# A Haar mixer with q and v fused, and an output projection split by k, in a post-norm layer on eight cores

## The diff under test

`mixer` lays q's and v's levels side by side in shared buffers and runs each forward level once over both (2,048, 1,024 and 512 elements) instead of once for each; the products and the inverse levels keep their sizes, and one resource `rc` stands for all of it. `wout_group(0)` first issues k = 0 to 6 of blocks 0 to 4 into five banks, then k = 7 of each, then blocks 5 to 7 whole; the output projection rotates over six banks (0 to 3, 6, 7) instead of four. The weight slots of the output projection wait for the buffers that they overlap, pair by pair, instead of for all of them.

```diff
@@ -385,42 +379,40 @@
         return v[:, :, 0:blk // 2], v[:, :, blk // 2:blk]
 
     def mixer(c):
-        s1q, d1q = v16(o_s1q, 1024), v16(o_d1q, 1024)
-        s2q, d2q = v16(o_s2q, 512), v16(o_d2q, 512)
-        s3q, d3q = v16(o_s3q, 256), v16(o_d3q, 256)
-        s1v, d1v = v16(o_s1v, 1024), v16(o_d1v, 1024)
-        s2v, d2v = v16(o_s2v, 512), v16(o_d2v, 512)
-        s3v, d3v = v16(o_s3v, 256), v16(o_d3v, 256)
-        r_cq, r_cv = r_cqp[0], r_cvp[0]
-        for (src, res_s, lv1) in ((qt, r_qt, (s1q, d1q)), (vt, r_vt, (s1v, d1v))):
-            e, o = _halves(src, 8)
-            r_dst = r_cq if src is qt else r_cv
-            tt(lv1[0].rearrange("p (b i) -> p b i", i=4), e, o, ALU.add, [res_s], [r_dst])
-            tt(lv1[1].rearrange("p (b i) -> p b i", i=4), e, o, ALU.subtract, [res_s], [r_dst])
-        stt(d1q, d1q, cons[:, 2:3], d1v, ALU.mult, ALU.mult, [r_cq, r_cv, r_consts], [r_cq])
-        for (s1, s2, d2, rr_) in ((s1q, s2q, d2q, r_cq), (s1v, s2v, d2v, r_cv)):
-            e, o = _halves(s1, 4)
-            tt(s2.rearrange("p (b i) -> p b i", i=2), e, o, ALU.add, [rr_], [rr_])
-            tt(d2.rearrange("p (b i) -> p b i", i=2), e, o, ALU.subtract, [rr_], [rr_])
-        stt(d2q, d2q, al3[:, c, 2:3], d2v, ALU.mult, ALU.mult, [r_cq, r_cv, r_alpha], [r_cq])
-        for (s2, s3, d3, rr_) in ((s2q, s3q, d3q, r_cq), (s2v, s3v, d3v, r_cv)):
-            e, o = _halves(s2, 2)
-            tt(s3.rearrange("p (b i) -> p b i", i=1), e, o, ALU.add, [rr_], [rr_])
-            tt(d3.rearrange("p (b i) -> p b i", i=1), e, o, ALU.subtract, [rr_], [rr_])
-        stt(s3q, s3q, al3[:, c, 0:1], s3v, ALU.mult, ALU.mult, [r_cq, r_cv, r_alpha], [r_cq])
-        stt(d3q, d3q, al3[:, c, 1:2], d3v, ALU.mult, ALU.mult, [r_cq, r_cv, r_alpha], [r_cq])
-        a2 = s2v
+        qv = v16(o_qt, 2 * TOK)
+        s1, d1 = v16(o_s1, 2048), v16(o_d1, 2048)
+        s2, d2 = v16(o_s2, 1024), v16(o_d2, 1024)
+        s3, d3 = v16(o_s3, 512), v16(o_d3, 512)
+        d1q, d1v = d1[:, 0:1024], d1[:, 1024:2048]
+        d2q, d2v = d2[:, 0:512], d2[:, 512:1024]
+        s3q, s3v = s3[:, 0:256], s3[:, 256:512]
+        d3q, d3v = d3[:, 0:256], d3[:, 256:512]
+        rc = r_cqp[0]
+        e, o = _halves(qv, 8)
+        tt(s1.rearrange("p (b i) -> p b i", i=4), e, o, ALU.add, [r_qt, r_vt], [rc])
+        tt(d1.rearrange("p (b i) -> p b i", i=4), e, o, ALU.subtract, [r_qt, r_vt], [rc])
+        stt(d1q, d1q, cons[:, 2:3], d1v, ALU.mult, ALU.mult, [rc, r_consts], [rc])
+        e, o = _halves(s1, 4)
+        tt(s2.rearrange("p (b i) -> p b i", i=2), e, o, ALU.add, [rc], [rc])
+        tt(d2.rearrange("p (b i) -> p b i", i=2), e, o, ALU.subtract, [rc], [rc])
+        stt(d2q, d2q, al3[:, c, 2:3], d2v, ALU.mult, ALU.mult, [rc, r_alpha], [rc])
+        e, o = _halves(s2, 2)
+        tt(s3.rearrange("p (b i) -> p b i", i=1), e, o, ALU.add, [rc], [rc])
+        tt(d3.rearrange("p (b i) -> p b i", i=1), e, o, ALU.subtract, [rc], [rc])
+        stt(s3q, s3q, al3[:, c, 0:1], s3v, ALU.mult, ALU.mult, [rc, r_alpha], [rc])
+        stt(d3q, d3q, al3[:, c, 1:2], d3v, ALU.mult, ALU.mult, [rc, r_alpha], [rc])
+        a2 = s2[:, 512:1024]
         a2e, a2o = _halves(a2, 2)
-        tt(a2e, s3q.rearrange("p (b i) -> p b i", i=1), d3q.rearrange("p (b i) -> p b i", i=1), ALU.add, [r_cq], [r_cv])
-        tt(a2o, s3q.rearrange("p (b i) -> p b i", i=1), d3q.rearrange("p (b i) -> p b i", i=1), ALU.subtract, [r_cq], [r_cv])
-        a1 = s1q
+        tt(a2e, s3q.rearrange("p (b i) -> p b i", i=1), d3q.rearrange("p (b i) -> p b i", i=1), ALU.add, [rc], [rc])
+        tt(a2o, s3q.rearrange("p (b i) -> p b i", i=1), d3q.rearrange("p (b i) -> p b i", i=1), ALU.subtract, [rc], [rc])
+        a1 = s1[:, 0:1024]
         a1e, a1o = _halves(a1, 4)
-        tt(a1e, a2.rearrange("p (b i) -> p b i", i=2), d2q.rearrange("p (b i) -> p b i", i=2), ALU.add, [r_cv, r_cq], [r_cq])
-        tt(a1o, a2.rearrange("p (b i) -> p b i", i=2), d2q.rearrange("p (b i) -> p b i", i=2), ALU.subtract, [r_cv, r_cq], [r_cq])
+        tt(a1e, a2.rearrange("p (b i) -> p b i", i=2), d2q.rearrange("p (b i) -> p b i", i=2), ALU.add, [rc], [rc])
+        tt(a1o, a2.rearrange("p (b i) -> p b i", i=2), d2q.rearrange("p (b i) -> p b i", i=2), ALU.subtract, [rc], [rc])
         mslice = mix[:, c * TOK:(c + 1) * TOK]
         me, mo = _halves(mslice, 8)
-        tt(me, a1.rearrange("p (b i) -> p b i", i=4), d1q.rearrange("p (b i) -> p b i", i=4), ALU.add, [r_cq], [r_mixc[c]])
-        tt(mo, a1.rearrange("p (b i) -> p b i", i=4), d1q.rearrange("p (b i) -> p b i", i=4), ALU.subtract, [r_cq], [r_mixc[c]])
+        tt(me, a1.rearrange("p (b i) -> p b i", i=4), d1q.rearrange("p (b i) -> p b i", i=4), ALU.add, [rc], [r_mixc[c]])
+        tt(mo, a1.rearrange("p (b i) -> p b i", i=4), d1q.rearrange("p (b i) -> p b i", i=4), ALU.subtract, [rc], [r_mixc[c]])
 
     for c in range(NCH):
         wap, wres = stream_slab(wq_d[c])
@@ -437,7 +429,9 @@
 
 
     wo_slot = [0]
-    r_woslot = [_Res().inherit(r_qt, r_vt, *r_cqp, *r_cvp) for _ in range(6)]
+    r_woslot = [_Res().inherit(r_qt), _Res().inherit(r_qt),
+                _Res().inherit(r_vt), _Res().inherit(r_vt),
+                _Res().inherit(*r_cqp), _Res().inherit(*r_cqp)]
     r_ybfp = [_Res().inherit(*r_cqp, *r_cvp), _Res().inherit(*r_cqp, *r_cvp)]
     r_ysq = _Res().inherit(*r_wstbf)
     E_OFF = [S0 + 77824, S0 + 79872, o_wstbf, o_wstbf + 2048, o_wstbf + 4096]
@@ -469,35 +463,62 @@
     r_etmp = [_Res().inherit(*r_cvp) for _ in range(6)]
     etmp_rr = [0]
 
+    WBANKS = [0, 1, 2, 3, 6, 7]
+    wout_rr = [0]
+
+    def _wout_mm(g, oc, bank, wbf, wres, ks, start, stop):
+        parts = []
+        for k in ks:
+            parts.append((
+                lambda e, bank=bank, k=k, g=g, wbf=wbf, s=start, st=stop, ks=ks: e.matmul(
+                    pb[bank], wbf[:, 128 * k:128 * (k + 1)],
+                    mix[:, k * TOK + g * TG: k * TOK + (g + 1) * TG],
+                    start=(s and k == ks[0]), stop=(st and k == ks[-1])),
+                (wres, r_mixc[k]), (r_pb[bank],)))
+        P.op("tensor", "pe", 1, *parts)
+
+    def _wout_tail(g, oc, bank, ybfp):
+        es_ = etmp_rr[0] % 6
+        etmp_rr[0] += 1
+        tmp = v32(o_etmp + 2048 * es_, TG)
+        P.op("scalar", "act", 1,
+             (lambda e, bank=bank, tmp=tmp, oc=oc: e.activation(
+                 out=tmp, in_=pb[bank], func=AF.Identity,
+                 bias=bias3[:, oc, 2:3], scale=1.0),
+              (r_pb[bank], r_bias), (r_etmp[es_],)))
+        xsl = v32(o_X + (oc * TOK + g * TG) * 4, TG)
+        ybf_w = [r_ybfp[g % 2]] + (r_wosl_e[2:] if g == 1 else [])
+        tt(ybfp[:, oc * TG:(oc + 1) * TG], tmp, xsl, ALU.add,
+           [r_etmp[es_], rXg[g]], ybf_w)
+        tt(_sq_ap(oc), ybfp[:, oc * TG:(oc + 1) * TG], ybfp[:, oc * TG:(oc + 1) * TG],
+           ALU.mult, [r_ybfp[g % 2]], [r_ysq])
+
     def wout_group(g):
         ybfp = v16(o_ybf + 8192 * (g % 2), NCH * TG)
-        for oc in range(NCH):
-            wbf, wres = wout_slab(g, oc)
-            bank = bank_rr[0] % 4
-            bank_rr[0] += 1
-            parts = []
-            for k in range(8):
-                parts.append((
-                    lambda e, bank=bank, k=k, g=g, wbf=wbf: e.matmul(
-                        pb[bank], wbf[:, 128 * k:128 * (k + 1)],
-                        mix[:, k * TOK + g * TG: k * TOK + (g + 1) * TG],
-                        start=(k == 0), stop=(k == 7)),
-                    (wres, r_mixc[k]), (r_pb[bank],)))
-            P.op("tensor", "pe", 1, *parts)
-            es_ = etmp_rr[0] % 6
-            etmp_rr[0] += 1
-            tmp = v32(o_etmp + 2048 * es_, TG)
-            P.op("scalar", "act", 1,
-                 (lambda e, bank=bank, tmp=tmp, oc=oc: e.activation(
-                     out=tmp, in_=pb[bank], func=AF.Identity,
-                     bias=bias3[:, oc, 2:3], scale=1.0),
-                  (r_pb[bank], r_bias), (r_etmp[es_],)))
-            xsl = v32(o_X + (oc * TOK + g * TG) * 4, TG)
-            ybf_w = [r_ybfp[g % 2]] + (r_wosl_e[2:] if g == 1 else [])
-            tt(ybfp[:, oc * TG:(oc + 1) * TG], tmp, xsl, ALU.add,
-               [r_etmp[es_], rXg[g]], ybf_w)
-            tt(_sq_ap(oc), ybfp[:, oc * TG:(oc + 1) * TG], ybfp[:, oc * TG:(oc + 1) * TG],
-               ALU.mult, [r_ybfp[g % 2]], [r_ysq])
+        if g == 0:
+            info = {}
+            for oc in range(5):
+                wbf, wres = wout_slab(g, oc)
+                bank = WBANKS[oc]
+                info[oc] = (bank, wbf, wres)
+                _wout_mm(g, oc, bank, wbf, wres, list(range(7)), True, False)
+            for oc in range(NCH):
+                if oc < 5:
+                    bank, wbf, wres = info[oc]
+                    _wout_mm(g, oc, bank, wbf, wres, [7], False, True)
+                else:
+                    wbf, wres = wout_slab(g, oc)
+                    bank = WBANKS[5] if oc == 5 else WBANKS[oc - 6]
```

(16 more changed lines are left out.)

## The program it belongs to

```python
# per layer, x is (2, 8192, 1024); shapes of heads: H = 16, Dh = 64
qkv = query @ W_qkv.T + b_qkv
q, v = qkv[..., :D], qkv[..., 2*D:]          # per head, along the tokens
cq, cv = haar_wavedec(q, 3), haar_wavedec(v, 3)
# one level: a = (e + o) / sqrt(2), d = (e - o) / sqrt(2), e/o even/odd tokens
prod = [cq[j] * wq[j] * cv[j] * wv[j] for j in range(3)] + [cq[3] * cv[3]]
a = prod[0]
for d in prod[1:]:
    a = haar_idwt_step(a, d)                 # ((a + d), (a - d)) / sqrt(2), interleaved
attn = a @ W_out.T + b_out
x = layernorm(x + attn)
x = layernorm(x + (silu(x @ wg.T) * (x @ wu.T)) @ wd.T)   # 3072 hidden, int8-valued weights
```

## Where the time went without the edit

| | before |
|---|---|
| median of 2 runs | 789.02 us (788.94 to 789.09) |
| profiled execution, time and span of its slowest core | 788.96 us, span 787.4 us |
| TensorE busy | 697.1 us, 89% |
| VectorE busy | 325.9 us, 41% |
| ScalarE busy | 194.2 us, 25% |
| TensorE busy, and granted clock as a share of full speed, 100 to 150 us | 49.23 of 50 us, 1.00 |
| the same, 150 to 170 us | 6.32 of 20 us, 0.57 |
| the same, 170 to 180 us | 9.01 of 10 us, 1.00 |

### Its profile

The page is one execution under the profiler, slowest core; times in us unless marked ns, Lnnn a source line. Parts: engine busy times, 40 slices in busy tenths (PEclk is TensorE's granted clock), DMA queues, the critical chain, the costliest instruction groups (busy, mean ns, idle before and its releaser), DMA issues.

```text
span 787.4 us, 9869 instructions; the slowest of 8 cores (784.1 to 787.4 us)
## 1 busy us (share of the span) xinstructions
PE 697.1 (89%) x3136; PEld 313.9 (40%) x3200; DVE 325.9 (41%) x572; ACT 194.2 (25%) x293; POOL 66.2 (8%) x115
## 2 busy tenths in 40 slices
PE   0299999669878999999999999999999999999980
PEld 0044444224333444444444444444444444444430
DVE  0238888855787522211221225433321221121546
ACT  1243343224332211111111232331111111123220
POOL 2001111000001111101110101001101111010000
PEclk9999999879999999999999999999999999999996
DMA  8933443334322222222252437323332225244513
GB/s 230 264 54 68 74 87 61 87 84 113 98 68 80 81 81 63 72 81 80 81 187 81 161 120 204 105 79 117 98 108 81 81 80 187 80 139 144 174 54 107
DMA packets 34514, 84.57 MB, mean 107 GB/s; under 512 B 4768, under 2 KB 4768, under 8 KB 33440
## 3 DMA queue, kind: packets, MB, share of 16 engines
q0 software_dynamic: 21696, 60.82, 27.1%
q1 hardware_dynamic: 12768, 23.11, 9.9%
HBM read 54.56 MB, written 10.49 MB: 83 GB/s over the span
## 4 chain that ended last, share of the span: by engine, by line
PE 70%; DVE 19%; DMA 4%; issue 4%; ACT 1%; DVEq 1%; another core or an unknown queue 0%; POOL 0%; ACTq 0%; POOLq 0%
PE pb L684 41%; PE pb L717 20%; DVE t_sc L272 11%; PE pb L481 4%; DMA t_sc<-wq 4%; DVE t_sc L291 3%; PE pb L371 2%; PE pb L518 2%; DVE t_mix L272 1%; PE pb L524 1%; DVE t_fsc L272 1%; DVE t_ntmp L272 1%; DVE t_ntmpbf L272 1%; DVEq L754 1%; DVE t_var L272 1%
## 5 line engine op out<-in xcount | busy, mean ns | idle before, releaser
L684 PE MATMUL pb<-t_sc 128*128 128x512 bf16 x1505 | 330.4, 379 | 2.4 <-ACT t_sg L693 0.8
L684 PEld LDWEIGHTS pb<-t_sc 128*128 128x128 bf16 x1536 | 150.2, 98 | 182.2 <-issue 1.2
L717 PE MATMUL pb<-t_h,t_mix 128*128 128x512 bf16 x752 | 165.2, 379 | 3.6 <-DVE t_h L698 2.8
L698 DVE TENSOR_TENSOR t_h<-pb,t_sg 128x512 bf16<-128x512 f32 x96 | 66.4, 692 | 236.0 <-PE pb L684 223.6
L371 PE MATMUL pb<-t_sc 128*128 128x512 bf16 x502 | 112.3, 383 | 35.9 <-DMA t_sc<-wq 35.3
L693 ACT ACTIVATE t_sg<-pb 128x512 f32<-128x512 f32 x96 | 57.1, 597 | 257.1 <-PE pb L684 239.9
L717 PEld LDWEIGHTS pb<-t_h,t_mix 128*128 128x128 bf16 x768 | 75.0, 98 | 93.7 <-issue 3.6
L272 DVE TENSOR_TENSOR t_sc<-t_sc 128x512 bf16<-128x512 bf16 (+2 forms) x192 | 88.6, 471 | 55.5 <-ACT t_sc L737 29.3
L371 PEld LDWEIGHTS pb<-t_sc 128*128 128x128 bf16 x512 | 50.3, 98 | 97.4 <-issue 38.1
L481 PE MATMUL pb<-t_mix,t_sc 128*128 128x512 bf16 x251 | 58.8, 391 | 16.8 <-DVE t_mix L272 14.2
L664 POOL DMA_DIRECT2D t_sc<-wgu x48 | 33.8, 704 | 396.6 <-PE pb L684 284.1
(11 more groups left out here) (39 smaller groups left out, 215.5 us busy)
## 6 DMA issues: line engine op xcount, KB each, us to landing
t_sc<-wgu POOLq DMA_DIRECT2D x48, 512.0 KB, 3.8
t_mix<-wd POOLq DMA_DIRECT2D x32, 768.0 KB, 4.5
t_sc<-wos SPq DMA_DIRECT2D x32, 256.0 KB, 2.8
t_X<-x POOLq DMA_DIRECT2D x4, 1024.0 KB, 17.8
t_X<-x SPq DMA_DIRECT2D x4, 1024.0 KB, 22.3
y<-t_X SPq DMA_DIRECT2D x8, 512.0 KB, 4.4
y<-t_fsc SPq DMA_DIRECT2D x8, 512.0 KB, 3.7
t_sc<-wq POOLq DMA_DIRECT2D x8, 256.0 KB, 5.6
```

What stands on the lines that cost most here:

```text
L684: lambda e, bank=bank, wsel=wsel, k=k, g=g, wgubf_ap=wgubf_ap: e.matmul(pb[bank], wgubf_ap[:, wsel * 1024 + 128 * k: wsel * 1024 + 128 * ( ...
L698: (lambda e, hsl=hsl, sgap=sgap, ubank=ubank: e.tensor_tensor(out=hsl, in0=pb[ubank], in1=sgap, op=ALU.mult), (r_pb[ubank], r_sg[pidx]), ( ...
L717: lambda e, bank=bank, hc=hc, gi=gi, wdbf_ap=wdbf_ap: e.matmul(pb[bank], wdbf_ap[:, 128 * hc:128 * (hc + 1)], h[:, hc * 1024 + gi * TG: hc ...
```

## Timing with the edit

The kernel needs nearly the same time, 0.4% less.

| | before | after |
|---|---|---|
| median time | 788.92 us (8 runs) | 785.53 us (9 runs) |
| ratio, 95% interval | | 0.996 (0.995 to 0.9971) |
| profiled execution, time and span of its slowest core | 788.96 us, 787.4 us | 785.15 us, 783.6 us |
| TensorE busy | 697.1 us, 89% | 704.3 us, 90% |
| VectorE busy | 325.9 us, 41% | 320.3 us, 41% |

The kernel is 3.4 us faster, 0.4%. 7.4 us were forecast. Three executions on record (one of the kernel before, two of experiments) took 830.68 to 907.58 us with one die's cores at a lower granted clock, and the medians compared leave them out.

The account below looks back on a forecast made before the run. VectorE was taken to bound the stretch from projections to output projection, with TensorE waiting. 2 us from the mixer and 5.4 from the early matmuls made 7.4: 789.0 - 7.4 = 781.6 us, range 778.5 to 785.5.

Parts of the forecast that it names:

- The fused mixer: Last mixer call: six operations fewer save about 1 us, and the backlog goes; the mix ends 2 us earlier.
- The longer hold of q's buffer: Fused first level, slower case: evictions stall TensorE about 1.5 us in each of eight chunks, about 794 us; chance 0.02.
- VectorE's tail of 1.32 us a block: After the mix: an add and a square per block bind; eight take 10.6 us, from about 163.6 to 174.1.
- by about 171: First group's blocks: TensorE, partly at half clock after its remaining idle time, is done by about 171 us.
- statistics at 173.6: First statistics matmuls start at about 173.6 instead of 180.97 us, 7.4 us earlier.
- the shift lasts to the end: Behind the first statistics: TensorE and VectorE run in the same order as before, so the 7.4 us should last.

Follow-up runs that it names:

- the split alone: Changed kernel's split output projection, six banks and new weight slots, with the mixer and its buffers as in the kernel before; 786.16 us, ratio 0.9961 to before.

## Afterwards

### Why the prediction was wrong

The forecast was 7.4 us less, 781.6 (778.5 to 785.5). The kernel took 785.53 instead of 788.92 us, 3.4 us less. The direction held; the size was out by a factor of two, and the time lies just outside the range.

**The main cause of the measured outcome.** The change takes about 4 us of waiting for VectorE out of the path, and moves TensorE's low-clock stretches instead of removing them. With useless matmuls in TensorE's waits over 2 us, which keep the granted clock up, the kernel before took 785.49 us and the changed one 781.73: the change is worth 3.76 us. The low clock costs the kernel before 789.25 - 785.49 = 3.8 us, taken on one chip, and the changed kernel 785.53 - 781.73 = 3.8 us, from two sets of runs (4.1 us if each time is set against that of before beside it, 788.92 and 789.25).

That the two prices are alike, and that 3.4 us are left of the 3.8, is in part luck. Up to the start of the down projection the low clock costs the kernel before 2.4 us (269.07 against 266.72 with its waits filled) and the changed kernel 4.5 us (267.35 against 262.82), so that only 1.7 us of the change's 3.9 arrive there. Behind it, the kernel before pays 1.7 us and the changed kernel nothing: its last statistics ran at full clock in the profiled execution. With them at the low clock as before, 1.6 us slower, the change would by estimate be worth 1.8 us.

**Where it moved.** Before, TensorE waited 13.6 us for the last mixer and ran the first group's blocks at the low clock; that delayed the first statistics by 2.2 us (32.68 against 30.51 with the wait filled, from the start of the output projection). The changed kernel has only half of those blocks left, VectorE is behind anyway, and the low clock costs nothing there (26.48 against 26.39). But now TensorE is done 3.7 us ahead of VectorE, the clock falls in this new wait, and the 16 statistics matmuls that everything waits for take 5.6 us instead of 3.45 (means of eight cores). With 14 extra matmuls in this wait alone they took 3.45 us again, the next group started 2.0 us earlier, and the kernel took 784.16 us, 1.4 us less than the changed one.

**Point by point.**

- *The fused mixer takes 12.8 us instead of 13.9 and its backlog goes, 2 us.* Right, and a little large. It took 12.9 us and began 0.17 us behind the last eviction; TensorE's restart on the mix came 1.65 us earlier, and with the mixer alone the kernel took 787.28 us, 1.5 us less.
- *The longer hold of q's buffer does no harm.* Right. ScalarE waited for it (2.82 us before one eviction of a chunk), the projections did not: 112.7 us before and 112.6 after from their first matmul to the output projection, as means of eight cores.
- *35 matmuls fill part of the wait, and VectorE's tail of 1.32 us a block binds.* Right in the mechanism. On the slowest core eight tails went from 163.5 to 174.5 us, forecast 163.6 to 174.1, and the statistics began 12.1 us behind TensorE's restart, 11.6 forecast. The first statistics came 6.2 us earlier in the means, 7.4 forecast; with the split alone the kernel took 786.16 us, 2.6 us less than before.
- *TensorE, partly at half clock behind its first wait, is done with the first group "by about 171".* It was done at 170.4. What follows from it was missed. **This is the step that failed:** from "done by 171" and "statistics at 173.6" there follows a wait of nearly 3 us, and the trace of the kernel before has such a wait: 3.03 us before the fourth group's statistics, eight of which then took 3.15 us instead of 1.89. (The same core also had 3.03 us before the third group's statistics, with no low clock behind, so the old trace gave a warning and not a certainty.) The forecast put the low clock only behind the first wait and let the statistics run at the old speed. So it booked the 2.2 us that the blocks no longer lose and did not book the 2.15 us that the statistics lose; 4.05 us were left where the second group's blocks start.
- *Behind the first statistics both engines run in the old order, so the shift lasts to the end.* Half right. VectorE's chain kept its length: from the first group's statistics to the fourth's it took 63.0 us before and 63.3 after, with both kernels' waits filled. But the low clock did not stay in place. Before, the fourth group's statistics ran at it on seven of eight cores, with VectorE's chain as the limit, so it was free (72.4 us from the end of the first statistics to the second slab of the feed-forward part, with or without the waits filled), and the wait before the second slab of the feed-forward part was short, 0.8 us. After, it was the third group's statistics that ran at the low clock on all eight cores, behind a 4.65 us wait, and the fourth's at full clock; TensorE then waited 2.7 us at that slab, and the matmuls behind it ran at the low clock, where TensorE is the limit: from there to the down projection took 160.5 us before, 162.0 after, 160.3 with the waits filled in either kernel. The one core of the kernel before with a 2.4 us wait there also took 161.9.
- *The end*, at which the forecast expected nothing. In the profiled executions the last statistics, behind a 2.41 us wait in both kernels, ran at the low clock on all eight cores before (5.2 us for the 16) and on none after (3.6 us). That is 1.6 of the 1.9 us that the change wins behind the start of the down projection, and it did not earn them by its design. Whether they come with the change or by chance is open: of the other executions only the cores' spans are on record. Their mean over the cores was 781.9 to 783.6 us in the changed kernel's ten executions, 782.2 in the profiled one, so that one is no outlier.

With the clock up throughout, the sum would have been 1.8 us from the mixer and 2.3 from the split (28.7, that is 30.51 less 1.8, to 26.39), 4.1 at the first statistics and 3.8 at the end.

### What to carry to other kernels

When a change shortens one wait of TensorE, list the waits that it leaves or makes, and book each at the clock that its kind left behind in the old trace, as a range where the same wait went either way; a gain read from a stage with a low clock holds only if no new wait gives the low clock to work that is on the path. A few useless matmuls in a wait are a cheap way to price this: filled and unfilled, the difference is what the clock costs. And look at each core: which wait ends up with the low clock differs from core to core, and a shift of 3 us changes it in stages that the change does not touch.

### What the runs showed of the hardware

- A TensorE wait did not act by its length alone. Waits of 1.9 us never lowered the clock for the statistics of the second group; one of 3.03 us did before the fourth group on seven cores and did not before the third on the same seven; 2.41 us before the last statistics did on eight cores of one kernel and on none of the other. With the split alone, waits of 2.0 to 2.1 us before the fourth group's statistics lowered it on four cores, and one of 2.97 us did not on another. The Trainium skill, page "TensorE: Matmul & The Clock Gate", section "Part 1: The HAM clock gate", says that the unit watches the engine's activity by a clock of its own, so that the point of change varies within the same kernel. The rows agree in that the same wait went either way; that this is the reason, no run here shows.
- Low-clock statistics cost twice the time: 3.57 us for eight matmuls, 1.89 at full clock.
- With its waits filled, TensorE on all eight cores held a mean granted clock of 0.99 (0.976 without), and the extra work, 105 matmuls or about 23 us of TensorE's time, cost nothing that shows: the changed kernel became 3.8 us faster with it.
- The cores' stages agree within 0.1 us once the clock is up (down projection 262.77 to 262.84 us behind the start of the output projection); with the clock free to fall they spread over 1.4 us (266.68 to 268.10).
